# K/V stage of a transformer-layer kernel: token sums of x and of its squares taken from TensorE, put on GpSimd and VectorE

### What is the reference?

```python
def _layernorm(x, axis=-1, eps=1e-5):
    m = jnp.mean(x, axis=axis, keepdims=True)
    v = jnp.var(x, axis=axis, keepdims=True)
    return (x - m) / jnp.sqrt(v + eps)
...
    q = (x @ wq + bq).reshape(B, S, H, D)
    k = (x @ wk + bk).reshape(B, S, HKV, D)
    v = (x @ wv + bv).reshape(B, S, HKV, D)
...
x = x + attn(_layernorm(x), ...)
x = x + ffn(_layernorm(x), ...)
```

### What was edited?

The sums of strips 1 to 7 leave TensorE; strip 0 keeps its own. GpSimd adds the 16 chunks of x of a strip into `stA`, 15 dependent adds of 512 columns with an f32 result, in a loop that stands behind its first loads (strips 0 to 4) and holds the later loads. ScalarE squares x in four pieces as before, and VectorE adds the squares into `accs`, 15 dependent adds too, spread over its work on the strip before. `moments` of strips 1 to 7 multiplies both by a full 128x128 matrix of 1/2048, so that the matmul also adds over the partitions; it is placed where it was and waits for the two counts (`px`, `pa`). The squares of K get a buffer of their own, the norm of K comes one V group earlier, the normalization of the own tokens is spread over strips 2 to 5, and the load of `wgt` moves behind the stage. The core of the diff:

```diff
--- before.py
+++ after.py
...
+        accs = WA.al('accs', [128, CK], F32)
+
+        ksq_v, ksq_x = V_sb[:, 24 * 512:28 * 512], xr[0][:, 4096:6144]
         rbA = [V_sb[:, 28 * 512 + j * 1024:28 * 512 + (j + 1) * 1024] for j in range(2)]
...
         def n_sq(j, p):
-            if j == 0:
-                return p
-            if j == 1:
-                return 4 + p
-            return 5 * j - 1 if p == 0 else 5 * j + p
-
-        def n_ksq(j):
-            return 8 if j == 0 else 39 if j == LASTK else 5 * j + 5
+            return 4 * j + p
+
+        def ksq(j):
+            return ksq_v if j < 6 else ksq_x
 
         def ln_rows(j):
...
                 e.wait_ge(*x_sem(j, p))
-                if p == 0 and j:
-                    e.wait_ge(S['rs'], 3 * j)
                 buf = sqr[n % 2]
...
             def moments(j):
-                e.wait_ge(S['stA'], j + 1)
                 if j:
                     e.wait_ge(S['k_max'], j)
-                else:
+                    e.wait_ge(S['rs'], 3 * j)
+                    e.wait_ge(S['px'], 15 * j)
+                    mm(mn_b[:, 0:CK], inv_sb, stA, True, True)
+                    e.wait_ge(S['pa'], 15 * j)
+                    mm(st_b[:, 0:CK], inv_sb, accs, True, True).then_inc(S['mom_pe'], 1)
+                else:
+                    e.wait_ge(S['stA'], 1)
                     e.wait_ge(S['dCon'], d_consts)
-                mm(mn_b[:, 0:CK], selm_sb, stA, True, True)
-                mm(st_b[:, 0:CK], selq_sb, stA, True, True).then_inc(S['mom_pe'], 1)
+                    mm(mn_b[:, 0:CK], selm_sb, stA, True, True)
+                    mm(st_b[:, 0:CK], selq_sb, stA, True, True).then_inc(S['mom_pe'], 1)
 
             def k_norm(j):
-                n = n_ksq(j)
-                e.wait_ge(S['sq_sc'], n + 1)
+                e.wait_ge(S['ksq'], j + 1)
                 if j < 2:
                     e.wait_ge(S['rb'], j + 1)
                 for kv in range(NKV):
                     i = mm(mn_b[32 * kv:32 * kv + 32, 0:CK], onb_sb[:, 0:32],
-                           sqr[n % 2][:, kv * CK:(kv + 1) * CK], True, True)
-                i.then_inc(S[f'sq_free{n % 2}'], 1)
+                           ksq(j)[:, kv * CK:(kv + 1) * CK], True, True)
+                i.then_inc(S['kn_pe'], 1)
 
             def v_mm(j, sub):
...
                 for sub in range(4):
                     v_mm(j, sub)
-                    if j < LASTK:
-                        sums(j + 1, sub)
-                    if j and sub == 1:
+                    if j and sub == 0:
                         k_norm(j)
...
+            def sq_sum(j, p):
+                n = n_sq(j, p)
+                e.wait_ge(S['sq_sc'], n + 1)
+                sv = sqr[n % 2].rearrange('p (c n) -> p c n', c=4)
+                if p == 0:
+                    e.wait_ge(S['mom_pe'], j)
+                    e.tensor_tensor(accs, sv[:, 0, :], sv[:, 1, :], op=ALU.add).then_inc(S['pa'], 1)
+                for c in range(2 if p == 0 else 0, 4):
+                    e.wait_ge(S['pa'], 15 * (j - 1) + 4 * p + c - 1)
+                    i = e.tensor_tensor(accs, accs, sv[:, c, :], op=ALU.add).then_inc(S['pa'], 1)
+
             def k_out(j, kv):
...
                         if kv == 0:
-                            stats_row(j)
                             variance(j)
                             own_rows(j)
                         else:
                             k_out(j, kv - 1)
+                        if 2 <= j <= 5 and kv < 2:
+                            own_ln((j - 2) // 2, 2 * (j % 2) + kv)
+                        if kv >= 2 and j < LASTK:
+                            sq_sum(j + 1, kv - 2)
                     k_out(j, NKV - 1)
                     std_column(j)
                 for sub in range(4):
-                    if 1 <= j <= 2:
-                        own_ln(j - 1, sub)
                     v_out(j, sub)
+                    if j == 0:
+                        sq_sum(1, sub)
+                    elif j < LASTK and sub in (0, 2):
+                        sq_sum(j + 1, 2 + sub // 2)
                     if j == 0 and sub < 2:
                         k_out(0, 2 * sub)
                         k_out(0, 2 * sub + 1)
-                    if sub == (1 if j else 3):
+                    if sub == (0 if j else 3):
...
             def squares(j, p):
                 n = n_sq(j, p)
-                if n >= 2:
+                if 2 <= n < 6:
                     e.wait_ge(S[f'sq_free{n % 2}'], n // 2)
+                elif n >= 6:
+                    e.wait_ge(S['pa'], 15 * ((n - 2) // 4 - 1) + 3 + 4 * ((n - 2) % 4))
                 e.wait_ge(*x_sem(j, p))
                 act(sqr[n % 2].rearrange('p (c n) -> p c n', c=4), x_view(j)[:, 4 * p:4 * p + 4, :],
                     AF.Square).then_inc(S['sq_sc'], 1)
...
             def k_out(j, kv):
-                n = n_ksq(j)
                 ks = K_sb[:, kv * S_ + j * CK: kv * S_ + (j + 1) * CK]
                 e.wait_ge(S['k_mul'], 4 * j + kv + 1)
                 e.wait_ge(S['dCon'], d_consts)
                 act(ks, c_k[kv][:, 0:CK], AF.Identity, bias=bk_sb[:, kv:kv + 1]).then_inc(S['k_out'], 1)
                 e.wait_ge(S['k_out'], 4 * j + kv + 1)
-                e.wait_ge(S[f'sq_free{n % 2}'], n // 2)
-                i = act(sqr[n % 2][:, kv * CK:(kv + 1) * CK], ks, AF.Square)
+                if j:
+                    e.wait_ge(S['kn_pe'], j)
+                if j == 6:
+                    e.wait_ge(S['v_pe'], 24)
+                i = act(ksq(j)[:, kv * CK:(kv + 1) * CK], ks, AF.Square)
                 if kv == NKV - 1:
-                    i.then_inc(S['sq_sc'], 1)
+                    i.then_inc(S['ksq'], 1)
...
                         if kv == 0:
                             moments(j)
-                        if kv == 1 and j < LASTK:
-                            squares(j + 1, 0)
+                        if kv in (1, 2) and j < LASTK:
+                            squares(j + 1, kv - 1)
                         if kv >= 1:
                             k_out(j, kv - 1)
                     k_out(j, NKV - 1)
                 if 0 < j < LASTK:
-                    for sub in range(3):
-                        squares(j + 1, sub + 1)
+                    for sub in range(2):
+                        squares(j + 1, sub + 2)
...
             load_x(3)
             e.wait_ge(S['dXr1'], 16)
             load_x(4)
-            for j in range(5, NCK):
-                e.wait_ge(S['v_pe'], 4 * (j - 3) + 4)
-                load_x(j)
+            for j in range(1, NCK):
+                e.wait_ge(*x_sem(j, 3))
+                e.wait_ge(S['mom_pe'], j)
+                xv = x_view(j)
+                e.tensor_tensor(stA, xv[:, 0, :], xv[:, 1, :], op=ALU.add).then_inc(S['px'], 1)
+                for c in range(2, NCH):
+                    e.wait_ge(S['px'], 15 * (j - 1) + c - 1)
+                    e.tensor_tensor(stA, stA, xv[:, c, :], op=ALU.add).then_inc(S['px'], 1)
+                if 3 <= j <= 5:
+                    e.wait_ge(S['v_pe'], 4 * (j - 1) + 4)
+                    load_x(j + 2)
+
             def load_wo(oc):
                 e.dma_start(out=wo_t[oc], in_=wo_h[oc]).then_inc(S[f'dO{oc // 2}'], 16)
...
+            for dst, src in ((selm_sb, c_selm), (selq_sb, c_selq), (bk_sb, bk_h), (idb_sb, c_idb), (inv_sb, c_inv)):
                 e.dma_start(out=dst, in_=src).then_inc(S['dCon'], 16)
             e.wait_ge(S['dX03'], 16)
...
-            for dst, src in ((ocf_sb, c_ocf), (wgt_sb, wgt_h), (onf_sb, c_onf), (sel4_sb, c_sel4),
+            for dst, src in ((ocf_sb, c_ocf), (onf_sb, c_onf), (sel4_sb, c_sel4),
                              (sel8_sb, c_sel8), (exps_sb, c_exp), (iot_sb, c_iot), (tri_sb, c_tri),
...
```

More of the change, by code:

```diff
@@ L44 @@
 SB_WORK = SB0 + 128 * 1024
-SB_GLB = 216064
+SB_GLB = 216960
 SB_END = 229376
@@ L104, in build_program @@
         _s8[32 * g:32 * g + 8, 0:8] = np.eye(8)
+    c_inv = nc.inline_tensor(np.full((128, 128), 1.0 / HID, np.float32), name='c_inv').ap()
     c_selm = nc.inline_tensor(_sm, name='c_selm').ap()
@@ L114, in build_program @@
     c_tri = nc.inline_tensor(_tri, name='c_tri').ap()
-    _exp = np.zeros((32, 9 * 128), np.float32)
-    for wi in range(4):
+    _exp = np.zeros((32, 5 * 128), np.float32)
+    for wi in range(2):
         for ei in range(8):
@@ L120, in build_program @@
             _exp[8 * wi + ei, col:col + 32] = 1.0
-    _exp[16:24, 8 * 128:] = 1.0
+    _exp[16:24, 4 * 128:] = 1.0
     c_iot = nc.inline_tensor(np.ascontiguousarray(np.broadcast_to(
@@ L210, in build_program @@
         sel8_sb = GLB.al('sel8', [128, 8], F32)
-        exps_sb = GLB.al('expd', [32, 9 * 128], BF16)
+        exps_sb = GLB.al('expd', [32, 5 * 128], BF16)
         onb_sb = GLB.al('onb', [128, 128], BF16)
@@ L227, in build_program @@
         gall = [GLB.al(f'gall{t}', [128, 128], BF16) for t in range(2)]
+        inv_sb = Arena(nc, (GLB.off + 31) // 32 * 32, SB_END, 'gi').al('inv', [128, 128], F32)
```

(13 more changed lines are left out.)

### Where does the old version spend its time?

The page is one execution under the profiler, slowest core; times in us unless marked ns, Lnnn a source line. Parts: engine busy times, 40 slices in busy tenths (PEclk is TensorE's granted clock), DMA queues, the critical chain, the costliest instruction groups (busy, mean ns, idle before and its releaser), DMA issues.

```text
span 2350.0 us, 32941 instructions; the slowest of 8 cores (2342.5 to 2350.0 us)
## 1 busy us (share of the span) xinstructions
PE 2301.0 (98%) x11776; PEld 1062.1 (45%) x11776; DVE 831.1 (35%) x1472; ACT 596.7 (25%) x758; POOL 78.2 (3%) x148
## 2 busy tenths in 40 slices
PE   6999999999999999999999999999999999999999
PEld 2444444444444444444454444444444544454444
DVE  3442256666653434333333332111333333333101
ACT  2444347777773321111111110000111111110000
POOL 1000000000000000000000000000000000000000
PEclk9999999999999999999999999999999999999999
DMA  9633112323344831432344227675322442235872
GB/s 158 110 53 55 19 28 47 61 44 65 74 78 126 194 93 35 85 66 49 58 86 86 49 47 157 161 173 122 66 50 56 86 85 51 51 65 96 185 160 85
DMA packets 58826, 200.71 MB, mean 85 GB/s; under 512 B 10152, under 2 KB 14632, under 8 KB 50480
## 3 DMA queue, kind: packets, MB, share of 16 engines
q0 software_dynamic: 23808, 139.99, 34.7%
q1 hardware_dynamic: 34864, 58.62, 7.8%
HBM read 313.14 MB, written 25.43 MB: 144 GB/s over the span
## 4 chain that ended last, share of the span: by engine, by line
PE 91%; DMA 3%; DVE 3%; issue 2%; ACT 1%; DVEq 0%; ACTq 0%; SPq 0%; POOLq 0%
PE pq L354 91%; DMA wc_rl<-linv_d 2%; DMA wkv_wk<-wk_h 1%; DMA dx_stg<-y_d 1%; DMA linv_d<-wc_lr 0%; ACT wc_p L1340 0%; DVE wkv_wv L877 0%; DVE wc_acc L1027 0%; DVE pp_acat L1072 0%; DVE wc_acc L1031 0%; DVE wc_qv L999 0%; ACT gl_qmx L1340 0%; DVE dw_ev L1241 0%; DVE wc_lr L1046 0%; DVE dp_d L1232 0%
## 5 line engine op out<-in xcount | busy, mean ns | idle before, releaser
L354 PE MATMUL pq<-dv_xln,dw_wsl 128*128 128x512 bf16 x3584 | 810.1, 379 | 0.2
L354 PEld LDWEIGHTS pq<-dv_xln,dw_wsl 128*128 128x128 bf16 x3584 | 350.0, 98 | 400.3 <-issue 3.3
L1340 ACT ACTIVATE ds_s<-pq 128x512 bf16<-128x512 f32 x224 | 122.2, 595 | 1123.3 <-PE pq L354 1123.3
L354 PE MATMUL pq<-dx_x2s,dw_wsl 128*128 128x512 bf16 x1792 | 390.2, 379 | 3.6 <-DVE dx_stg L1306 2.1
L1340 ACT ACTIVATE wc_p<-pq,gl_nb 128x1024 bf16<-128x1024 f32 (+4 forms) x288 | 296.6, 1042 | 98.7 <-PE pq L354 96.1
L1272 DVE TENSOR_TENSOR ds_x<-ds_s,pq 128x512 bf16<-128x512 bf16 x108 | 74.4, 689 | 647.7 <-PE pq L354 647.7
L354 PEld LDWEIGHTS pq<-dx_x2s,dw_wsl 128*128 128x128 bf16 x1792 | 175.0, 98 | 214.3 <-issue 4.9
L354 PE MATMUL pq<-wc_p,pp_V 128*128 128x512 bf16 (+3 forms) x576 | 160.7, 361 | 7.2 <-DVE wc_acc L1031 4.1
L1306 DVE TENSOR_TENSOR dx_stg<-pq,dx_stg 128x512 f32<-128x512 f32 x64 | 41.7, 687 | 340.2 <-PE pq L354 312.1
L354 PE MATMUL pq<-dp_c,dw_wsl 128*128 128x512 bf16 x512 | 149.5, 379 | 1.7 <-DVE dp_d L1232 1.7
L354 PE MATMUL pq<-pp_xlnown,wc_wq 128*128 128x512 bf16 x512 | 145.2, 379 | 0.0
(11 more groups left out here) (179 smaller groups left out, 1563.6 us busy)
## 6 DMA issues: line engine op xcount, KB each, us to landing
dw_wsl<-w_h POOLq DMA_DIRECT2D x56, 1216.0 KB, 9.9
dw_wsl<-w2b_h POOLq DMA_DIRECT2D x16, 960.0 KB, 10.5
dw_wsl<-w2a_h POOLq DMA_DIRECT2D x16, 896.0 KB, 9.8
wa_xr<-x_tiles POOLq DMA_DIRECT2D x6, 2048.0 KB, 15.7
wc_wq<-wq_h POOLq DMA_DIRECT2D x16, 512.0 KB, 5.9
wo_w<-wo_h POOLq DMA_DIRECT2D x16, 512.0 KB, 6.0
dw_ev<-xo_oc SPq DMA_DIRECT2D x32, 256.0 KB, 7.7
xres_d<-dw_ev SPq DMA_DIRECT2D x32, 256.0 KB, 5.0
```

The lines of the kernel that those rows point to most:

```text
L354: return e.matmul(out, w, x, start=start, stop=stop, skip_group_check=True)
L1340: return e.activation(out=out, in_=src, func=func, **kw)
```

### How long did it take before?

| what | before |
|---|---|
| time, median of 3 runs | 2351.15 us |
| the profiled execution, its own time | 2351.57 us |
| its span, slowest core (all: 2342.5 to 2350.0) | 2350.0 us |
| TensorE matmuls busy | 2301.0 us, 98% |
| VectorE busy | 831.1 us, 35% |
| ScalarE busy | 596.7 us, 25% |
| GpSimd busy | 78.2 us, 3% |
| 137 to 169 us (one strip): TensorE / VectorE / ScalarE / GpSimd busy | 32.00 / 8.91 / 14.33 / 0.53 us |
| 40 to 60 us: TensorE busy, its granted clock | 15.19 of 20 us, 0.83 |
| 60 to 300 us: granted clock in each stretch of 25 us | 1.00 |

### What did the forecast say?

The prediction took TensorE to bound the K/V stage (busy 32.00 of 32 us a strip): 2351 - 18 (sums gone) + 33 (wait for GpSimd's first adds) + 3 (half rate) = 2369 us; predicted 2371, range 2355 to 2396.

### Did it help?

Run time went up by 3.9%.

The change makes the kernel slower: 2440.9 and 2443.4 us in the executions that are compared, against 2351.24 us before, a ratio of 1.0389 with a 95% interval of 1.0373 to 1.0406. (The median of all four executions is 2559.85 us, because in two of them the cores of one die ran at a lower clock; the comparisons leave such executions out.)

A forecast was written before the change was run, and what follows sets the result against it.

The forecast's parts named there:

- The sign: Whole kernel: slower, 2371 us against 2351; chances 0.01 faster by over 2%, 0.87 within 2%, 0.12 slower by over 2%.
- the first wait: At `moments(1)` TensorE stands for GpSimd's strip 1 adds, issued behind strip 4's load: 33 us at twice 682 ns an add.
- 3 us of lower clock: After TensorE's stand at `moments(1)`, short of work, it runs at half rate for a while: some 3 us.
- VectorE's 15 adds, 10.2 us a strip at 682 ns, fit its idle time: K/V stage: VectorE, busy 8.91 of 32 us a strip, was to take the adds of squares in its idle time.
- Later strips leave some 28 us between two `moments`, enough for such adds; a few us are added for interference: Strips after strip 1: GpSimd's 15 adds, 20.5 us at twice 682 ns, were to fit between `moments`.
- The rival that gave 2397 us and more: GpSimd and VectorE hold each other up: GpSimd add 2.04 us, first stall 43, six strips lose about 3 each; chance 0.12.
- The gain: K/V stage: 28 groups of eight sum matmuls, 0.64 us each, leave TensorE: 18 us off the path.

### Why was the prediction wrong?

The main cause of the slower time is that GpSimd's adds stretch VectorE's work, and that VectorE needs that work done before it can release K. With 14 of GpSimd's 15 adds of each strip left out and nothing else changed, the kernel took 2382 us in place of 2441; with GpSimd's first adds also moved earlier, so that only this effect was tested, 2358 in place of 2405, 47 us. VectorE's add of 512 f32 columns went from a mean of 975 back to 691 ns, and TensorE's wait for the squares of K from 9.45 to between 2.06 and 2.34 us in each of strips 2 to 5. The second cause is the one wait for GpSimd's first adds: with them moved ahead of two loads, the kernel took 2404 to 2406 us, 36 us less. Not all of the 36 is that wait: core 7 itself ended 26 us earlier (its K/V stage 23, as smaller waits for VectorE came up in strips 0 and 1), and the cores that had set the changed kernel's time at a lower clock no longer lagged.

Point by point:

- The forecast was 2371 us, no change within 2%, with a range of 2355 to 2396; it was 2441. The sign, and the first wait, were read rightly from the profile of before: GpSimd issues its loads in order, the load of strip 4 waits for strip 3, and the first adds stand behind it. The sum had 33 us of wait and 3 us of lower clock behind it; measured were 28.6 and 2.9 on core 7. An add alone took 1.15 us, 1.28 from start to start. The Trainium skill (GPSIMD Engine Reference, 3.1 Elementwise — side-by-side cycle accounting) gives 4497 ns for an add of 2048 fp32 columns, from which the forecast estimated 1.24 us; the trace agrees within a tenth.
- The step that failed is "VectorE's 15 adds, 10.2 us a strip at 682 ns, fit its idle time". It counted busy time over a strip, 8.91 of 32 us, and neither the place in the queue nor a changed duration. VectorE took its instructions in program order, one after another; seven adds and four own-token operations had been put ahead of the last scaling of K, and they took 17.5 us there (7.71 + 9.77 in strip 3) where the old durations give 9.7 (4 x 1.22 + 7 x 0.69). The 7.8 us of difference cover the whole fall of the wait (9.45 to 2.06) when GpSimd's adds were taken out. With the adds of squares moved behind the V groups, everything else as changed, the kernel took 2397 to 2399 us in place of 2441; and even unstretched, with 14 of GpSimd's 15 adds left out and its first add early, their old place ahead of K cost about 15 us (2358 against 2342 to 2345). Place and stretch do the harm together.
- "Later strips leave some 28 us between two `moments`, enough for such adds; a few us are added for interference" looked at the wrong engine. The forecast asked whether GpSimd would still meet its time, and it did: its adds slowed from 1.15 to 1.47 us, 15 of them ended in some 25 us, and no later strip waited for them. The rival that gave 2397 us and more, with a chance of 0.12, had the right cause, two engines that hold each other up, but put the price on GpSimd (adds of 2.04 us; measured 1.47). The Trainium skill (SBUF — State Buffer, Who interferes with whom) says that a VectorE instruction with two SBUF inputs contends with a GpSimd instruction that reads SBUF, and one with at most one, outside the two-port modes, does not. The trace agrees: 682 to 947 ns and 1.22 to 1.99 us for the former, 686 ns unchanged for a reduction with one input.
- The lower clock was counted once, behind the first wait. It came back behind each of the six later waits, 10.6 us in all on core 7.
- The gain was mis-sized a little: 18 us were forecast from the gap of 0.64 us behind a V group. With 14 of GpSimd's adds left out and VectorE's adds behind the V groups, a strip without waits for K took 30.16 us in place of 32.17, which is 14 us in seven strips; in the changed kernel itself the waits and the lower clock add up to 92.6 us on core 7 and the stage grew by 76.7, which leaves 16. The new `moments` waits some 0.3 us between its two matmuls, and the norm of K, alone behind a V group, costs some 0.2 us more than behind the sums.
- That the norm of K now comes one V group earlier is where the wait shows, not why there is one: moved behind the fourth V group it left 2418 to 2420 us, with a 6.99 us wait for the first V buffer instead. Only in strip 1 does a wait of 2.35 us stay there when VectorE has nothing ahead of K, and that one is ScalarE's.

### What carries over to other kernels?

Work moved to an idle engine is not free for its neighbours: before GpSimd gets elementwise work on SBUF, look at which VectorE instructions beside it read two SBUF inputs and are awaited, and price these at the stretched duration. An engine's idle share says nothing of what stands ahead of the one instruction that the busy engine waits for; read the order in its queue. And an engine that issues loads in order makes compute placed behind them as late as the last load's wait.

### What did the runs show of the hardware that had not been expected?

VectorE and GpSimd slow each other, but less than by taking turns: in strip 3 a VectorE add took up to 1.43 us and a GpSimd add 1.67 from start to start (23.32 us for 14), against 0.69 and 1.28 alone. In these 23.32 us VectorE did operations with two SBUF inputs that take 10.4 us alone (4 x 1.22 + 7 x 0.69 + 0.68); one after the other with 14 adds of 1.15 us they would have taken 26.5.

A wait of only 2.06 us lowered TensorE's clock in some strips (mean 0.62 in the 4.5 us behind it, near the 1.2 GHz level) and not in others (1.00, the 2.4 GHz level), in one and the same run.

In the changed kernel cores 0 and 1 had a granted clock of 0.81, between the two levels, in strips 2 to 5, also long after a wait, where the other six were back at 1.00; their strips took 44.4 to 44.7 us in place of 41.0, and they ended 12 to 16 us after core 7. With 14 of GpSimd's 15 adds left out and nothing else changed, cores 2 and 3 had it too (0.81 from 120 to 240 us), so it does not hang on those adds. No run shows what brings it on; the kernel before did not have it in this stage, and the run with only the first adds moved had it in none of its cores (0.985 to 0.986 over the span).
